# Dummy products in LayerNorm waits, a later wait for stores, an earlier first output, a later column-transform group

### What is the reference?

```
x = depthwise_conv3x3(x) + x                      # (32, 56, 56, 64), float32
x = x + afno(ln(x))                               # rfft2, two block layers, soft shrink, irfft2
x = ln(x)
x = x + galerkin(x)                               # q, k, v; k and v normalised by head; q (k^T v) / N
x = ln(x)
x = x + gelu(x @ w_up.T + b_up) @ w_down.T + b_down

# afno, on the spectrum xr + i*xi, 16 blocks of 4 channels:
o1r = relu(mm(xr, w1[0]) - mm(xi, w1[1]) + b1[0])
o1i = relu(mm(xi, w1[0]) + mm(xr, w1[1]) + b1[1])
o2r = mm(o1r, w2[0]) - mm(o1i, w2[1]) + b2[0]     # o2i alike
```

### What does the change do?

The column transform's last group (number 7) is computed behind the first step of layer 1 and the first ReLU, into bank 0; its copy on VectorE comes behind the first step's ReLUs. In the first pair, the first chunk's output addition goes between the two taps of chunk 1. In LayerNorm 2, ahead of the waits of groups 4, 5 and 6, TensorE computes two, two and one products that nobody reads, into the bank that the next product overwrites. The wait for the stores moves to a block of its own behind the barrier and the clearing; the semaphore of the stores is not one of those cleared.

```diff
+LATE = 7
+def dh_bank(g):
+    return l1_bank(0, 0) if g == LATE else g
+WAITED = {4: 2, 5: 2, 6: 1}
...
-                    bank(g, n * T2).rearrange("p (k r h) -> p k r h", r=2, h=H))
+                    bank(dh_bank(g), n * T2).rearrange("p (k r h) -> p k r h", r=2, h=H))
...
-                for g, (first, n) in enumerate(KW_JOBS):
+                def column_transform(g):
+                    first, n = KW_JOBS[g]
                     wait_shared(pe, zt_act, zt_dve, g)
                     for i, k in enumerate(range(first, first + n)):
-                        mm = pe.matmul(ps[:, g, i * T2:(i + 1) * T2], tk_tile[0:T2, k, :],
+                        mm = pe.matmul(ps[:, dh_bank(g), i * T2:(i + 1) * T2], tk_tile[0:T2, k, :],
                                        wt["k_dft_h"][:, :], start=True, stop=True)
                     mm.then_inc(dh_mm, 1)
+                for g in range(LATE):
+                    column_transform(g)
...
-                        if step == 0:
+                        if step == 0 and j == LATE:
+                            wait_shared(pe, zt_act, zt_dve, LATE)
+                        elif step == 0:
                             wait_shared(pe, f_act, f_dve, j)
                         elif j < HC - 1:
                             wait_relu(pe, (step - 1) * HC + j + 1)
                         elif step == 1:
-                            wait_relu(pe, 0)
+                            wait_shared(pe, f_act, f_dve, LATE)
...
                     for sub in range(2):
                         layer1(step, sub)
+                    if step == 0:
+                        wait_relu(pe, 0)
+                        column_transform(LATE)
...
                     if t >= 5:
                         g = t - 5
+                        if g in WAITED:
+                            held = KV_BANKS[g - 1]
+                            pe.wait_ge(x3_out, groups_done + held + 1)
+                            for _ in range(WAITED[g]):
+                                pe.matmul(bank(held, 2 * P), wt["k_centre"][:, :], wt["w_down"][:, 0:2 * P], start=True, stop=True)
                         pe.wait_ge(ln2_out, groups_done + g + 1)
...
-                for g in range(1, 8, 2):
+                def frequency_copy(g):
                     dve.wait_ge(dh_mm, steps_done + g + 1)
                     dve.tensor_copy(*frequencies(g)).then_inc(f_dve, 1)
+                for g in range(1, LATE, 2):
+                    frequency_copy(g)
...
                 for step in range(len(STEPS)):
                     hidden(step)
+                    if step == 0:
+                        frequency_copy(LATE)
...
                         for t in range(taps_done, taps_done + NEXT_TAPS[c]):
+                            if c == 1 and t == taps_done + 1:
+                                output(0)
...
-                    if c >= 1 and (final or c < LN1_FROM):
+                    if c >= 1 and (final or 1 < c < LN1_FROM):
                         output(c - 1)
...
-                sp.wait_ge(stored, 16 * PAIRS * len(STORES))
...
         nc.all_engine_barrier(sems_to_clear=all_sems)
+        with nc.Block() as block:
+            @block.sync
+            def _(sp):
+                sp.wait_ge(stored, 16 * PAIRS * len(STORES))
```

### Where does the old version spend its time?

The page is one execution under the profiler, slowest core; times in us unless marked ns, Lnnn a source line. Parts: engine busy times, 40 slices in busy tenths (PEclk is TensorE's granted clock), DMA queues, the critical chain, the costliest instruction groups (busy, mean ns, idle before and its releaser), DMA issues.

```text
span 354.4 us, 6958 instructions; the slowest of 8 cores (350.8 to 354.4 us)
## 1 busy us (share of the span) xinstructions
PE 329.1 (93%) x2702; PEld 212.5 (60%) x2702; DVE 238.7 (67%) x442; ACT 220.5 (62%) x451; POOL 105.6 (30%) x120
## 2 busy tenths in 40 slices
PE   0999989999989998999999999999997998999993
PEld 0579963469648885434555994349755887444431
DVE  3978477865797958998466458976599968811111
ACT  1188557860588939656645638872379948676660
POOL 2335993369114811333400001330003740100000
PEclk9999999999998999999999999999999999999998
DMA  7841061000000000001010035000000000001011
GB/s 169 272 129 59 4 148 42 0 2 2 2 0 1 4 0 2 0 0 80 0 52 27 2 95 122 0 2 2 2 0 0 4 0 2 0 0 49 31 52 54
DMA packets 4895, 12.48 MB, mean 35 GB/s; under 512 B 896, under 2 KB 3712, under 8 KB 4608
## 3 DMA queue, kind: packets, MB, share of 16 engines
q1 hardware_dynamic: 4864, 12.04, 11.7%
HBM read 5.50 MB, written 3.21 MB: 25 GB/s over the span
## 4 chain that ended last, share of the span: by engine, by line
PE 79%; DVE 11%; ACT 5%; DMA 2%; issue 2%; SPq 0%; DVEq 0%
PE ps L1163 12%; PE ps L1149 12%; PE ps L970 7%; PE ps L983 7%; PE ps L1061 5%; PE ps L1077 4%; PE ps L949 4%; PE ps L1028 3%; PE ps L1040 3%; PE ps L550 2%; PE ps L1068 2%; DMA xin<-in_x_dram 2%; PE ps L1050 2%; DVE tk L1499 2%; PE ps L1002 2%; PE ps L863 2%
## 5 line engine op out<-in xcount | busy, mean ns | idle before, releaser
L1359 ACT ACTIVATE big<-ps,up_b 128x448 f32<-128x448 f32 x112 | 60.6, 649 | 27.9 <-PE ps L1149 27.8
L1149 PE MATMUL ps<-u_sb,up_w 64*128 64x448 f32 x224 | 50.6, 560 | 2.5 <-ACT u_sb L1339 2.1
L1163 PE MATMUL ps<-big,kept_w 128*64 128x448 f32 x224 | 45.6, 546 | 0.0
L1674 POOL TENSOR_SCALAR ostage<-u_sb,second_w,y_b 128x448 f32<-128x448 f32 x14 | 18.8, 1341 | 82.8 <-DVE u_sb L1571 59.1
L1149 PEld LDWEIGHTS ps<-u_sb,up_w 64*128 64x128 f32 x224 | 22.2, 186 | 28.0 <-issue 16.5
L1233 ACT ACTIVATE big<-ps,kept_w 128x392 f32<-128x392 f32 (+1 forms) x64 | 33.1, 602 | 6.9 <-PE ps L970 6.9
L1402 DVE TENSOR_SCALAR big<-ps,kept_w 128x392 f32<-128x392 f32 (+1 forms) x64 | 36.2, 631 | 0.1
L1647 POOL TENSOR_TENSOR sx<-sx,sq 128x392 f32<-128x392 f32 (+1 forms) x14 | 14.6, 1042 | 68.7 <-DVE sq L1413 68.7
L478 DVE SCALAR_TENSOR_TENSOR x<-xin,first_w,x 128x440 f32<-128x440 f32 (+8 forms) x21 | 30.1, 1431 | 0.5
L970 PE MATMUL ps<-parts,l_w 32*128 32x392 f32 (+1 forms) x256 | 29.0, 532 | 1.0 <-DVE big L1402 1.0
L1061 PE MATMUL ps<-kv_w,flat 128*112 128x256 f32 x112 | 29.4, 388 | 0.0
(11 more groups left out here) (159 smaller groups left out, 627.7 us busy)
## 6 DMA issues: line engine op xcount, KB each, us to landing
parts<-parts SPq DMA_DIRECT2D x24, 98.0 KB, 2.2
xin<-in_x_dram SPq DMA_DIRECT2D x1, 1568.0 KB, 9.1
big<-in_prep_dram SPq DMA_DIRECT2D x1, 1345.0 KB, 12.5
out_dram<-ostage SPq DMA_DIRECT2D x2, 672.0 KB, 3.0
xin<-in_x_dram SPq DMA_DIRECT2D x1, 896.0 KB, 7.2
parts<-parts SPq DMA_DIRECT2D x8, 112.0 KB, 2.3
out_dram<-ostage SPq DMA_DIRECT2D x2, 448.0 KB, 2.4
out_dram<-ostage SPq DMA_DIRECT2D x4, 224.0 KB, 3.1
```

Source lines behind the costliest of these rows:

```text
L1149: pe.matmul(bank(banks[job], CH), up_w[rows, u * P:(u + 1) * P], u_sb[rows, c % U_SLOTS, :], start=True, stop=True).then_inc(up_mm, 1)
L1163: mm = pe.matmul(ps[b * C:(b + 1) * C, down_banks[c], 0:CH], wt["w_down"][:, u * C:(u + 1) * C], m_hid[:, c % 2, 2 * u + b, :], start=(u = ...
L1359: act.activation(m_hid[:, c % 2, j, :], bank(banks[job], CH), ACT.Gelu, bias=up_b[:, j // 2:j // 2 + 1]).then_inc(gelu_out, 1)
L1674: pool.tensor_scalar(ostage[:, c * CH:(c + 1) * CH], u_sb[:, c % U_SLOTS, :], col["n3_g"], y_b[:, :], ALU.mult, ALU.add).then_inc(res_out, 1)
```

### How long did it take before?

| what | value |
|---|---|
| median of 3 runs (range) | 356.38 us (356.19 to 358.18) |
| profiled execution: its time, its span | 356.74 us, 354.4 us |
| PE, VectorE, ScalarE, GpSimd busy | 93%, 67%, 62%, 30% |
| span and mean granted clock, cores 0 to 3 | 354.4 (0.993), 350.9 (1.000), 352.4 (0.995), 352.4 (0.993) |
| the same, cores 4 to 7 | 350.8 (1.000), 353.1 (0.999), 352.8 (1.000), 351.9 (0.993) |
| PE in the chain that ended last | 79%, then DVE 11%, ACT 5% |
| one layer 1 step of 16 records, later steps | 1.70 us |
| last stores, issue to landing | 3.1 us (median) |

### What happened to the run time?

New time over old: 0.9832, so faster.

| | before | after |
|---|---|---|
| median, range, runs | 356.39 us, 356.11 to 358.18, 6 | 350.51 us, 350.19 to 350.99, 6 |
| profiled execution: time, span | 356.74 us, 354.4 us | 350.62 us, 348.6 us |
| spans of the eight cores | 350.8 to 354.4 us | 347.3 to 348.6 us |
| PE busy | 93% | 95% |

The ratio is 0.9832, with a 95% interval of 0.9818 to 0.9847: 5.9 us faster. The forecast was 353.0 us with a range of 351.0 to 355.3, so the direction was right and the time lies under the range.

A forecast was written before the change was run, and what follows sets the result against it. TensorE, busy 93% of the span, sets the pace nearly everywhere. Gains of 1.3 + 1.6 + 0.4 + 0.7 = 4.0 us, less 0.6 us, take 356.4 to 353.0 us, 80% between 351.0 and 355.3.

The forecast's parts named there:

- First output: First pair's MLP, first chunk's output addition moved between chunk 1's taps: removes a TensorE wait of 0.4 us, once.
- End: After the last store's issue: barriers and clears, some 1.5 us, run beside the transfer; with the added block's end, 0.7 us gained.
- LayerNorm 2: Input transposes' waits for VectorE: dummies shorten none but remove the clock dip behind, about 1.6 us, of which 1.3 count.
- Column group: Last column-transform group moved behind layer 1's first step: 0.8 us per pair, 1.6 in all; core 0's 1.0 us wait mostly gone.
- The 0.6 us taken off for waits that come back: Allowance subtracted from the 4.0 us sum for waits returning in the chains through VectorE and ScalarE.
- The way to the other side: Late group's VectorE copy delays step 1, dummies overrun norms without holding the clock: about 357.5 us; over 1% slower 0.06.

### Why the time fell by 5.9 us and not by 3.4

The kernel became faster because four places on the chain of the slowest core became shorter: the end by 2.45 us (1.15 from the barrier and 1.3 from a late landing), the first pair's MLP by 1.4, layer 1 by 1.6 (0.4 a pair, and 0.9 from a hold-up of some cores), and LayerNorm 2 by 1.0; against this the start took 0.6 us longer on that core in the profile of after, mostly in an idle time of the row transform that has no cause in the profile. The forecast had these places and the direction, but two of its sizes were far too small and its allowance had no ground; so 350.51 us fell under the range that began at 351.0.

- **First output, "removes a wait of 0.4 us": the step that failed first.** It took the price from the list of waits. With only the output addition put back behind the second convolution tap, the stage took 72.9 us on all eight cores instead of 71.5: 1.39 us. The waiting product and the one ahead of it use 64 rows of TensorE each and normally run side by side. The one ahead ran alone from 151.20 us, the waiting one started at 152.59, and only the 0.37 us behind the first one's modelled end counted as idle. In the kernel before with the wait put one product sooner, the list showed 1.5 us and the stage was no longer than before (72.84 to 72.88 us on the seven cores at full clock), though products one after the other would have made it 0.4 us longer. The Trainium skill, "TensorE: Matmul & The Clock Gate", Part 3, says that products on different row groups run concurrently in the array; that trace agrees, four records after the wait taking the 0.95 us that two took.
- **End, "0.7 us": mis-sized, 1.15 us and 1.3 more.** The forecast took the added block's end as a cost. With the wait for the stores put back in the main block alone, the time from TensorE's last product to the end was 4.11 to 4.19 us against 2.93 to 3.05: barrier and clearing run beside the transfer, and the added block's end does not show. The other 1.3 us, on core 0, the forecast did not have at all. Its last store landed in 3.2 us where five other cores' took 1.9. The forecast reckoned with 3.1 us for a store; that was the median of four stores, of which the two at the end took 1.9 and 3.2 us. (With 3.1 us, 1.6 us were left to the span's end, not 1.5.)
- **Why that landing came sooner.** On the cores with the late landing, and on no others, a packet of instructions was fetched in the half microsecond behind the store's issue: three cores of the kernel before, six with the dummies alone taken out, none of the changed kernel. With ten short products in another place instead of the dummies, the fetch came 4 to 7 us ahead of the issue and the end was 3.0 to 3.1 us on all eight cores, though the clock dips stayed. So the fetch moves without what the dummies compute, and the same number of instructions at another place is enough; with one profile of each kernel that is well supported, not proven. It is a matter of chance as well: the kernel before with only its wait moved one product had no late landing on any core. That the packet delays the store through a shared DMA engine would fit the few packets that come last, but was not tested. The Trainium skill, "Runtime: NRT & Kernel Launch", Instruction fetch mechanics, has each sequencer fetch blocks of 16 KiB over a DMA queue of its own, with the cost mostly hidden; the traces show such a packet of 0.02 MB on a queue for instructions, and where it fell just behind the last store's issue, a landing 0.7 to 1.3 us later.
- **LayerNorm 2, "1.3 us from the clock": the mechanism right, the size 0.3 too high, 1.03 us measured.** The dummies do not lengthen the stretch: cores at full clock take 53.5 us with and without them. Half clock over some 3.4 us cost 1.03 and not 1.6; 0.36 us of the difference is a wait for VectorE that core 1, without the dip, has there and core 0 has not, and the rest stays open. Which cores dip changes with the run: 9 of 32 in the four profiled kernels without the dummies, none of 32 in the four with them. In the 16 runs of the three kernels that kept the dummies and took back another part, three had one core with a mean clock of 0.995 or less, so they do not rule every dip out. The forecast also counted core 2 among the cores with the dip, by its mean clock of 0.995; its clock fell behind the last product instead, and its LayerNorm 2 took 53.5 us.
- **Column group, "0.8 us per pair, and on core 0 most of the 1.0 us wait": the total of 1.6 us met by luck, the parts not.** With only the group put back, the steady cost was 0.37 us a pair, less than half of the 0.8: the second step of layer 1, behind the moved products, still took 2.06 us, where a later one takes 1.7. The other 0.87 us of core 0's 1.6 came from the wait that the forecast named and left out of its sum. The hold-up of 0.87 us in the first pair was on cores 0, 5 and 6, where a small VectorE operation took 1.2 to 1.3 us behind a GpSimd addition. Now VectorE waits for TensorE behind it, and a moderate length costs nothing: on core 4 of the changed kernel it took 0.82 us and the ReLUs still waited 0.54 us for TensorE. The change gives it room and does not remove it: in the kernel that differs from the changed one by the stores' wait alone, it took 2.07 us on core 2, and the stage 0.60 us more. The Trainium skill, "SBUF — State Buffer", two separate sides, calls the port pair of VectorE and GpSimd an exclusive lock held for the whole instruction. Beside GpSimd's additions the traces agree, with ends 0.05 us apart. Beside its multiplications they do not: an operation that began 0.06 us behind one of 2.48 us ended 1.04 us behind its start, and here the measurement decides.
- **The 0.6 us taken off for waits that come back: none came back.** The later parts of the chain are the same to 0.03 us, since TensorE sets their pace there. Without this allowance the same sum gives 352.4 us.
- **The way to the other side**, the late copy holding the second step back and the dummies overrunning, did not happen: TensorE's wait for the ReLUs in layer 1 is gone from the list, and of 5.5 us of waits in LayerNorm 2 1.5 remain beside the dummies.

### What carries over to other kernels?

Where products share TensorE by row groups, read a wait's price from the start of the partner ahead to the start of the waiting product, not from the idle time on the list. Judge a change on the slowest core and on the undisturbed ones apart: what seems one term (a landing, a clock, a hold-up) can be a chance event that hits some cores, and since the slowest core sets the time, removing such an event there is worth up to its full size, as far as the next slowest core allows. A mean clock does not say where the clock was low; look at the stretch. Put what closes a kernel beside the last transfer, and look at whether an instruction fetch falls just behind the issue of that transfer.

### What did the hardware show that was not expected?

- One fetch of instructions (0.02 MB) within 0.5 us behind the issue of the last 224 KB store: landing in 2.6 to 3.2 us on all nine such cores; on the one whose packets are shown, the last came one by one. Where the fetch came over 3 us ahead, or over 1 us behind, 1.9 to 2.05 us on all 55.
- In the kernels with twenty instructions more on TensorE per pair that fetch came 4 to 7 us ahead of the store, which brought as much at the end of an affected core (about 1.2 us) as holding the clock brought in LayerNorm 2 (1.03 us).
- A VectorE operation of 56 columns took 1.33 us instead of 0.25, ending 0.05 us after a GpSimd addition that began before it; on TensorE's chain this was 0.87 us. Beside a GpSimd multiplication of 2.48 us the same operation ended 1.04 us behind the multiplication's start when it began in its first 0.7 us, and was not held up when it began 0.9 to 1.5 us behind it.
